# The residual of a gated graph network moved from feature layout to token layout, and the split of the next group's h0 moved ahead

## The edit

A third copy of the input is loaded, `x_res`, in token layout (512 KB a group, 32 loads). The last state is read back without the input, and `add_x` becomes one VectorE addition of 128x1024 elements at the end of slots 1 and 2, ahead of the layer norm's statistics, writing `y`; statistics and normalisation then read `y` in order, no longer `ytok` with its columns interleaved. Before, it was two additions of 128x512 inside `begin` of slots 5 and 0. h0 is not needed after the first step any more: the next group's loads are issued in slots 2 and 3, behind their swaps, and `x_res` in slots 3 and 4; `out` is stored in slots 4 and 5 instead of 3 and 4. `split_h0` goes, and one `feed` makes the parts of the next slot's state, whichever step that is, in the place where later steps had it: on ScalarE behind the copies of u, on VectorE behind `begin`. The first iteration does this too, and one more iteration is written out ahead of the loop on VectorE.

```diff
@@ -60,6 +59,7 @@
         ytok = [sb(f"ytok{s}", [P, GB, P, C]) for s in range(STREAMS)]
         back = [nc.dram_tensor(f"back{s}", (GB, NQ, Q, NQ, Q * C), F32, kind="Internal").ap()
                 for s in range(STREAMS)]
+        x_res = [sb(f"x_res{s}", [P, GB, D]) for s in range(STREAMS)]
         h0 = [sb(f"h0_{s}", [P, C, TOK]) for s in range(STREAMS)]
         h = [sb(f"h{s}", [P, C, TOK]) for s in range(STREAMS)]
         feat = [sb(f"feat{s}", [P, 2, C, TOK], F32R) for s in range(STREAMS)]
...
@@ -143,7 +142,8 @@
             return i * (C * SLOTS) + (C * k + c + 1)
 
         def by_fed(i, k, c):
-            return i * (C * REG) + (C * k + c + 1)
+
+            return i * (C * SLOTS) + (C * k + c + 1)
 
         def by_group(i, s, each=1):
             return i * (STREAMS * each) + each * (s + 1)
@@ -185,6 +185,12 @@
             def load_h0(i, s):
                 sp.dma_start(h0[s][:, :, :], x_feat[i * STREAMS + s].rearrange("p (c t) -> p c t", c=C)
                              ).then_inc(h0_loaded[s], 16)
+
+            def load_x_res(i, s, first):
+                if not first:
+                    sp.wait_ge(y_summed, by_group(i - 1, s))
+                sp.dma_start(x_res[s][:, :, :], x_tok[i * STREAMS + s].rearrange("p (b d) -> p b d", b=GB)
+                             ).then_inc(x_res_in[s], 16)
 
             def store_y(i, s):
                 sp.wait_ge(norm_done, by_group(i, s))
@@ -209,19 +215,16 @@
                 q = before(i, k)
                 if q:
                     swap(q)
-                if k == 0 and not first:
-                    sp.wait_ge(h_done, by_slot(i - 1, SLOTS - 1, C - 1))
-                    load_h0(i, 1)
                 if k < STREAMS and not last:
                     sp.wait_ge(a_done, by_slot(i, k, C - 1))
                     load_x(i + 1, k)
-                if k == 3 and not first:
-                    store_y(i - 1, 0)
-                if k == 4 and not first:
-                    store_y(i - 1, 1)
-                if k == SLOTS - 1 and not last:
-                    sp.wait_ge(h_done, by_slot(i, SLOTS - 2, C - 1))
-                    load_h0(i + 1, 0)
+                if k in (2, 3) and not last:
+                    sp.wait_ge(h_done, by_slot(i, k - 2, C - 1))
+                    load_h0(i + 1, k - 2)
+                if k in (3, 4):
+                    load_x_res(i, k - 3, first)
+                if k in (4, 5) and not first:
+                    store_y(i - 1, k - 4)
 
             sp.dma_start(adj[:, :], adj_t).then_inc(adj_in, 16)
             load_x(0, 0)
@@ -268,13 +271,10 @@
                     mm.then_inc(a_done, 1)
 
             def slot(i, k, first, last):
-                s, t = where(k)
+                s, _ = where(k)
                 start_up = first and k == 0
 
-                if t == 0:
-                    pe.wait_ge(h0_lo_done, by_group(i, s, C))
-                else:
-                    pe.wait_ge(feat_lo_done, by_fed(i, k - STREAMS, 1))
+                pe.wait_ge(feat_lo_done, by_fed(i, k, C - 1))
                 if start_up:
                     pe.wait_ge(w_ready, 1)
                 for o in range(C):
@@ -343,21 +343,22 @@
                     act.wait_ge(a_done, by_slot(i, k, c))
                     nc.scalar.activation(a[:, 0, c, :], ps_a[:, c, :], ACT.Copy).then_inc(a_hi_done, 1)
 
-            def split_h0(i, s):
-                act.wait_ge(h0_loaded[s], i * 16 + 16)
-                for c in range(C):
-                    nc.scalar.activation(feat[s][:, 0, c, :], h0[s][:, c, :], ACT.Copy).then_inc(h0_hi_done, 1)
+            def feed(i, k, c):
+
+                s, t = where(k)
+                if t == 0:
+                    act.wait_ge(h0_loaded[s], i * 16 + 16)
+                else:
+                    act.wait_ge(h_done, by_slot(i, k - STREAMS, c))
+                nc.scalar.activation(feat[s][:, 0, c, :], h_of(k)[:, c, :], ACT.Copy).then_inc(feat_hi_done, 1)
 
             def slot(i, k, first, last):
                 q = before(i, k)
                 for o in range(C):
                     act.wait_ge(u_done, by_slot(i, k, o))
                     nc.scalar.activation(u[:, o, :], ps_r[:, o, :], ACT.Copy).then_inc(u_copied, 1)
-                    if q and where(q[1])[1] < T - 1:
-                        qs, _ = where(q[1])
-                        act.wait_ge(h_done, by_slot(*q, o))
-                        nc.scalar.activation(feat[qs][:, 0, o, :], h[qs][:, o, :], ACT.Copy
-                                             ).then_inc(feat_hi_done, 1)
+                    if not (last and k == SLOTS - 1):
+                        feed(*after(i, k), o)
                 if q:
                     act.wait_ge(rh_lo_done, by_slot(*q, 1))
                 for o in range(C):
@@ -371,10 +372,6 @@
                     act.wait_ge(z_added, by_slot(i, k, o))
                     nc.scalar.activation(z[:, o, :], ps_z[:, o, :], ACT.Sigmoid,
                                          bias=gate_bias[:, 0, o:o + 1]).then_inc(z_sig, 1)
-                if k == SLOTS - 1 and not last:
-                    split_h0(i + 1, 0)
-                if k == 0:
-                    split_h0(i, 1)
                 tanh(i, k)
                 if not (last and k == SLOTS - 1):
                     split_a(*after(i, k))
@@ -387,7 +384,8 @@
             act.wait_ge(ident_zero, 1)
 
             nc.scalar.activation(table_first[:, :], zero[:, :], ACT.Sigmoid)
-            split_h0(0, 0)
+            for c in range(C):
+                feed(0, 0, c)
             split_a(0, 0)
             act.wait_ge(bias_ready, 1)
             for k in range(SLOTS):
@@ -397,13 +395,6 @@
                     slot(i, k, False, False)
             for k in range(SLOTS):
                 slot(ITERS - 1, k, False, True)
-
-            act.wait_ge(stored[1], (ITERS - 1) * 16)
-            for j in range(2):
-                act.wait_ge(end_t_done, j + 1)
-                half = slice(GB // 2 * j, GB // 2 * (j + 1))
-                nc.scalar.activation(y[1][:, half, :], ps_a[:, j, :].rearrange("p (b d) -> p b d", d=D),
-                                     ACT.Copy).then_inc(end_y_copied, 1)
 
         @block.vector
         def _(dve):
@@ -425,10 +416,10 @@
                 link(nc.vector.tensor_copy(wt[name][:, 0, :, :], w[:, 0:C, :]))
                 lo(wt[name][:, 1, :, :], w[:, 0:C, :], wt[name][:, 0, :, :]).then_inc(w_ready, 1)
 
-            def split_h0(i, s):
-                for c in range(C):
-                    dve.wait_ge(h0_hi_done, by_group(i, s, C) - (C - 1 - c))
-                    lo(feat[s][:, 1, c, :], h0[s][:, c, :], feat[s][:, 0, c, :]).then_inc(h0_lo_done, 1)
+            def feed(i, k, c):
+                s, _ = where(k)
+                dve.wait_ge(feat_hi_done, by_fed(i, k, c))
+                lo(feat[s][:, 1, c, :], h_of(k)[:, c, :], feat[s][:, 0, c, :]).then_inc(feat_lo_done, 1)
 
             def split_a(i, k, c):
                 dve.wait_ge(a_hi_done, by_slot(i, k, c))
@@ -449,16 +440,9 @@
 
             def new_h(q, c):
                 qi, qk = q
-                s, t = where(qk)
+                s, _ = where(qk)
                 dve.wait_ge(step_done, by_slot(qi, qk, c))
-                ins = nc.vector.tensor_tensor(h[s][:, c, :], cand[:, c, :], h_of(qk)[:, c, :], ALU.add)
-                ins.then_inc(last_h if t == T - 1 else h_done, 1)
-
-            def add_x(q, c):
-                qi, qk = q
-                s, _ = where(qk)
-                dve.wait_ge(last_h, by_group(qi, s, C) - (C - 1 - c))
-                nc.vector.tensor_tensor(h[s][:, c, :], h[s][:, c, :], h0[s][:, c, :], ALU.add
+                nc.vector.tensor_tensor(h[s][:, c, :], cand[:, c, :], h_of(qk)[:, c, :], ALU.add
                                         ).then_inc(h_done, 1)
 
             def turn(q, c):
@@ -474,11 +458,18 @@
                                     h[s][:, c, :].rearrange("p (n f) -> p n f", f=Q)
                                     ).then_inc(turn_done, 1)
 
+            def add_x(i, s):
+                dve.wait_ge(ytok_in[s], ytok_in_by(i))
+                dve.wait_ge(x_res_in[s], i * 16 + 16)
+                nc.vector.tensor_tensor(y[s].rearrange("p b (c d) -> p b c d", c=C),
+                                        ytok[s].rearrange("p b d c -> p b c d"),
+                                        x_res[s].rearrange("p b (c d) -> p b c d", c=C), ALU.add
+                                        ).then_inc(y_summed, 1)
+
             def norm_stats(i, s):
-                dve.wait_ge(ytok_in[s], ytok_in_by(i))
+                dve.wait_ge(y_summed, by_group(i, s))
                 for b in range(GB):
-                    ins = nc.vector.bn_stats(stats[s][:, b, :],
-                                             ytok[s][:, b, :, :].rearrange("p d c -> p (d c)"))
+                    ins = nc.vector.bn_stats(stats[s][:, b, :], y[s][:, b, :])
                 ins.then_inc(stats_done, 1)
 
             def mean_and_var(i, s):
```

(68 more changed lines are left out.)

## The program it belongs to

```python
def _layernorm(x, axis=-1, eps=1e-05): ...
    # (x - mean) / sqrt(var + eps)

def gnn(x, adj):                     # x: (128, 128, 256), adj: (128, 128); T = 3
    h = x
    for _ in range(3):
        a = einsum('nm,bmd->bnd', adj, h)
        av = concatenate([a, a], axis=-1)
        z = sigmoid(lin(av, w3) + lin(h, u3))
        r = sigmoid(lin(av, w4) + lin(h, u3))
        hv = tanh(lin(av, w5) + lin(r * h, u5))
        h = (1 - z) * h + z * hv
    return h

out = _layernorm(x + gnn(x, adj))    # over the last axis, 256
```

## The kernel as it stood

| what | value |
|---|---|
| median of three runs | 1642.87 us (1640.35 to 1644.2) |
| the profiled execution: its own time | 1644.51 us |
| its span in the trace | 1642.7 us |
| mean granted TensorE clock | 0.986 of full |
| TensorE matmuls busy | 1556.4 us, 95% |
| VectorE busy | 1207.1 us, 73% |
| ScalarE busy | 831.7 us, 51% |
| DMA of the program (queue q1) | 150.57 MB, 32.9% of 16 engines |
| chain that ended last, by engine | PE 57%, DVE 15%, DMA 14%, issue 7%, SPq 3%, ACT 2% |
| of it, DMA into h from x_feat | 8% |

### Its profile

One profiled execution on the slowest core, in us unless ns is written; L12 is line 12 of the kernel. 1 busy time (PEld: TensorE's weight loads), 2 busy tenths in 40 slices (PEclk: granted clock), 3 DMA queues, 4 the chain that ended last, 5 costly groups with the idle time before them and its releaser, 6 DMA issues.

```text
span 1642.7 us, 21213 instructions
## 1 busy us (share of the span) xinstructions
PE 1556.4 (95%) x7304; PEld 1270.3 (77%) x7304; DVE 1207.1 (73%) x2190; ACT 831.7 (51%) x1348; POOL 60.0 (4%) x73
## 2 busy tenths in 40 slices
PE   8999999999899999989999999999999989999996
PEld 6877878788787787878778787787877878778774
DVE  6767778687776867767777677776777867677676
ACT  4545445454554554545555454554545545455453
POOL 0001000000000000000000000000000000000000
PEclk9999999999999999999999999999999999999998
DMA  4232333323333333333233332423333242333322
GB/s 155 65 89 78 113 92 87 105 77 102 89 102 89 85 94 99 92 89 95 83 107 84 94 97 77 115 77 104 88 89 102 89 107 77 97 89 97 82 78 77
DMA packets 265651, 152.40 MB, mean 93 GB/s; under 512 B 203936, under 2 KB 252704, under 8 KB 265632
## 3 DMA queue, kind: packets, MB, share of 16 engines
q1 hardware_dynamic: 264912, 150.57, 32.9%
q10 hardware_dynamic: 720, 1.58, 0.3%
HBM read 85.53 MB, written 66.58 MB: 93 GB/s over the span
## 4 chain that ended last, share of the span: by engine, by line
PE 57%; DVE 15%; DMA 14%; issue 7%; SPq 3%; ACT 2%; DVEq 0%; POOL 0%; POOLq 0%
PE ps_c L250 21%; PE ps_r L250 20%; PE ps_z L250 11%; DMA h<-x_feat 8%; PE ps_a L267 6%; DMA back<-turned 6%; SPq L204 3%; DVE cand L447 3%; DVE turned L473 3%; DVE cand L441 2%; DVE a L411 2%; DVE h L454 2%; DVE h L461 1%; ACT feat L349 1%; DVE feat L411 1%
## 5 line engine op out<-in xcount | busy, mean ns | idle before, releaser
L250 PE MATMUL ps_r<-a,w_parts 128*128 128x512 f32 x1152 | 302.1, 413 | 49.0 <-DVE a L411 49.0
L250 PEld LDWEIGHTS ps_r<-a,w_parts 128*128 128x128 f32 x1152 | 221.0, 195 | 118.9 <-issue 39.2
L250 PE MATMUL ps_r<-feat,u_parts 128*128 128x512 f32 x1152 | 293.6, 404 | 14.6 <-DVE feat L411 14.2
L250 PE MATMUL ps_z<-a,w_parts 128*128 128x512 f32 x1152 | 285.5, 396 | 0.0
L250 PE MATMUL ps_c<-a,w_parts 128*128 128x512 f32 x1152 | 284.4, 395 | 0.0
L250 PE MATMUL ps_c<-rh,u_parts 128*128 128x512 f32 x1152 | 284.1, 395 | 0.0
L441 DVE TENSOR_TENSOR cand<-cand,h 128x512 f32<-128x512 f32 x190 | 130.8, 688 | 175.1 <-ACT cand L338 175.1
L250 PEld LDWEIGHTS ps_z<-a,w_parts 128*128 128x128 f32 x1152 | 217.6, 189 | 53.7
L250 PEld LDWEIGHTS ps_r<-feat,u_parts 128*128 128x128 f32 x1152 | 210.1, 189 | 62.4 <-issue 11.6
L250 PEld LDWEIGHTS ps_c<-a,w_parts 128*128 128x128 f32 x1152 | 215.9, 187 | 52.9
L250 PEld LDWEIGHTS ps_c<-rh,u_parts 128*128 128x128 f32 x1152 | 215.9, 187 | 52.9
(11 more groups left out here) (41 smaller groups left out, 1115.8 us busy)
## 6 DMA issues: line engine op xcount, KB each, us to landing
back<-turned SPq DMA_DIRECT2D x95, 512.0 KB, 2.9
tok<-back SPq DMA_DIRECT2D x256, 128.0 KB, 3.2
x_in<-x_tok SPq DMA_DIRECT2D x32, 512.0 KB, 4.7
out<-y SPq DMA_DIRECT2D x32, 512.0 KB, 2.6
h<-x_feat SPq DMA_DIRECT2D x31, 512.0 KB, 4.5
ytok<-back SPq DMA_DIRECT2D x124, 128.0 KB, 3.2
raw_w<-w_t SPq DMA_DIRECT2D x2, 512.0 KB, 7.7
raw_u<-u_t ACTq DMA_DIRECT2D x2, 256.0 KB, 7.3
```

What stands on the lines that cost most here:

```text
L250: last = pe.matmul(ps[:, o, :], wt[name][:, w, c, o * P:(o + 1) * P], parts[:, d, c, :], start=begin and c == 0 and n == 0, stop=end and c ...
```

## Timing with the edit

Run time went down by 5.5%.

The kernel after the change takes 1551.55 us (median of four runs, 1550.91 to 1551.95) against 1643.02 us of the kernel before in the same comparison: a ratio of 0.9445, with a 95% interval of 0.9429 to 0.9461.

A forecast was written before the change was run, and what follows sets the result against it. TensorE was taken to bound the kernel; 1643 less 75 us of stops at the turns plus 3 us of added costs gave about 1570 us, with a range of 1556 to 1598 us.

The forecast's parts named there:

- The cause: Around the iteration's turn: h0's load (4.68 us) begins only behind the swap, delaying ScalarE's split, VectorE's split and next `begin`.
- The size: TensorE's stops at the turns: gain at least 63.2 us of idle time, at most 93 us; 75 us taken.
- The surplus is matmuls at a lower clock: TensorE behind the stops: slower-clocked matmuls make up what the gain has beyond 63.2 us, up to 93 us.
- The two additions: Slots 5 and 0: two additions on the path, replaced by the addition of 128x1024 in slots 1 and 2.
- The costs that were added in: Tail: token addition costs about 1 us net; first slot: ScalarE waits earlier for stream 1's h0, 1 to 2 us.
- VectorE's gap of 2.66 us: Slots 1 and 2, behind the statistics: idle time into which the 128x1024 addition, about 1.4 us, falls.
- The strongest way to the slow side: Slots 2 to 4: h0 and x_res loads delay the token state, 2.6 us lost in each; about 1685 us.

## Afterwards

### Why the gain was seen and its size was missed

**The cause was named rightly.** The prediction held that the load of h0, issued only behind the swap (the state's way through HBM), made ScalarE's split late, that VectorE stood in line behind it, and that TensorE then waited for the low part of the next aggregation. The late load is the main cause: with the early load alone, the additions and splits left where they were, the kernel took 1556.11 us against 1642.05 us before. That is 85.9 us, of the 91.5 us (1643.02 to 1551.55 us) that the whole change brought. The load itself did not get faster (4.5 us in both kernels); it is now issued two to three slots ahead. The Trainium skill, page "DMA: Bandwidth & Descriptors", section "Rules for kernel authors", gives this as a rule: issue a DMA early, compute, and wait on its semaphore late. The trace agrees: a load of the same 4.5 us no longer stops TensorE in the loop. One link was not in the prediction: ScalarE's tanh, which VectorE needs next, stood behind ScalarE's split too, and in the turn that was read it came 3.22 us late, about as late as VectorE (3.34 us).

**The size was the step that failed.** The prediction bounded the gain by 63.2 us, TensorE's waits for the two splits, and by 93 us, 6.2 us at each of 15 turns (a turn being the passage from slot 4 of an iteration to slot 2 of the next), and took 75 us. This term of the sum was too small. The kernel before lost 92.6 us, just short of the upper bound: its slots began 1600.30 us apart from first to last, and 95 slots without a stop take 1507.65 us; 90 us of it were lost at the turns, 6.0 us each on average. The distance at the one turn that was read was nearly true of all, and counting slots to the end of the run would have shown it. The range left the upper bound out as well: 1643 - 93 + 3 is 1553 us, and its lower end was 1556. The waits were also read as about two an iteration, where their row counts are 31 and 20, over three a turn. What 75 us left out can be read from two turns of the kernel before, slots 0 and 1 of each (the stop stands in brackets):

```profile
107.33 3.06 PE L250 MATMUL ps_r<-feat,u_parts 128*128 128x512 f32 x12 [0.47 <-DVE feat L411]
112.32 3.07 PE L250 MATMUL ps_r<-a,w_parts 128*128 128x512 f32 x12 [1.93 <-DVE a L411]
...
126.67 3.07 PE L250 MATMUL ps_r<-feat,u_parts 128*128 128x512 f32 x12 [1.11 <-DVE feat L411]
131.15 3.07 PE L250 MATMUL ps_r<-a,w_parts 128*128 128x512 f32 x12 [1.41 <-DVE a L411]
```

```profile
208.91 3.06 PE L250 MATMUL ps_r<-feat,u_parts 128*128 128x512 f32 x12 [0.83 <-DVE feat L411]
213.98 4.61 PE L250 MATMUL ps_r<-a,w_parts 128*128 128x512 f32 x12 [2.01 <-DVE a L411]
...
228.53 3.05 PE L250 MATMUL ps_r<-feat,u_parts 128*128 128x512 f32 x12
232.59 3.06 PE L250 MATMUL ps_r<-a,w_parts 128*128 128x512 f32 x12 [1.00 <-DVE a L411]
```

The first turn shows 4.92 us of waits at full clock, the second 3.84 us and 1.55 us more for twelve matmuls at a lower clock; by the starts of their slots they lost 5.9 and 6.2 us. On average the six turns at full clock lost 5.6 us and the nine with a slowed group 6.2 us: the lower clock added 0.6 us to a turn, not 1.55. Summed over the run, waits (63.2 us) and slow matmuls (about 14 us, in nine turns) give 77 us; the other 15 us are in neither. In part they are lost overlap: without a stop the next gate starts some 0.16 us before the modelled end of the last one, and at a stop it can't; over the 51 stops this makes 8.6 us. Another 1.0 us is in the first slot; the remainder wasn't put down to single rows.

**What gives the loss is how late VectorE comes, not the sum of TensorE's waits.** A late load made VectorE 3.34 us late, twice a turn, and the slack before TensorE has to wait is about 0.43 us: 2 x 3.34 - 0.43 = 6.25 us in the turn that was measured, which lost 6.2 us. Over all turns the two latenesses were 3.01 and 3.41 us on average, which gives 6.0 us, and 6.0 us were lost. That such a sum comes out in the run where it is read is no test of it, since VectorE's next step is paced by TensorE again on both sides of a turn; the test is a kernel where it was forecast. With stream 0's load alone early, stream 1's late load cost 42.7 us over both early, 2.85 us a turn, where 3.34 - 0.43 = 2.9 was expected. With stream 1's alone early, stream 0's cost 53.9 us, of which 12.4 us are twelve matmuls at a lower clock in each of eight turns. With the residual alone moved, which lets the swap and the load behind it start sooner, VectorE was 2.60 and 2.00 us late, and the kernel took 1615.29 us, 4.3 us a turn above the kernel after, where 2.60 + 2.00 - 0.43 is 4.2.

**"The surplus is matmuls at a lower clock" was about half right.** They make up 14 of the 29 us by which the loss exceeds the waits.

**The two additions.** The prediction had them on the path in slots 5 and 0. They were, but mainly through the swap that they held up: moved alone, with the loads left late, they brought 26.8 us (1642.05 to 1615.29 us). Together with the early load they add little: the kernel after is about 5 us faster than the one with the early load alone (spans 1549.1 and 1554.6 us). Most of it lies in slots 5 and 0, where with the early load alone TensorE's first matmuls on a came 0.26 us a turn late; how it divides between the additions and the earlier place of the split was not tried.

**The costs that were added in were not there.** 3 us were set aside for tail and start; the tail took the same (32.06 us from the last slot's start before, 32.01 after), and the first slot began 0.45 us sooner and took 16.40 instead of 16.88 us. The addition of 128x1024 took 1.22 us and fell into VectorE's gap of 2.66 us in slots 1 and 2, as forecast.

**The strongest way to the slow side did not come.** The prediction feared that the new loads would delay the token state, at about 1685 us. With 16.8 MB more to load behind the swaps, the read-back of the token state took 3.2 us per piece in both kernels, and TensorE did not wait for it once.

TensorE's busy time misleads here: at 95% of the span it leaves at most 86 us to gain, and the span fell by 93.6 us. The sum for the same 7304 matmuls shrank by 30.6 us, while weight loads went from 1270.3 to 1261.6 us. The Trainium skill says on the page "Perfetto Trace Analysis", section "Identifying the Most-Contended Engine", that the busy share of matmuls is not a good measure of how close a kernel is to the roofline, and names the busy share of weight loads as one to use instead. The trace agrees: that share was 77% before, which left room for the 93.6 us, and is 81% after.

### What to carry to other kernels

Where an engine that runs in order waits for a load, look at how late its next step begins against an undisturbed period, and take that lateness, less the slack, times the number of occurrences: read at one turn here it gave 15 times 6.25, about 94 us, for both loads, where 92.6 us were lost and the waits of the bounding engine fell short by a third. In advance it gave 43.5 us for one load: stream 1's alone cost 42.7 us, and stream 0's alone 53.9 us, as a lower clock behind the stops came on top. Count periods over the whole run before choosing between the sum of the waits and the distance measured at one place. What keeps a buffer occupied late (here a residual read at the end of a group) can cost more than the work it does, and here a second copy of the input (the queue at 39.2% of the 16 engines instead of 32.9%) cost nothing that showed.

### What was not expected of the hardware

The clock did not fall after every stop of the same length: in the kernel with stream 1's load early, stops of 1.96 us left it at full in some turns, and in eight others twelve matmuls took 4.6 us instead of 3.05, with 0.83 of the full clock granted over 10 us, part of it at the 1.2 GHz level. Behind the stops of the kernel with stream 0's load early, which were at most 1.4 us, no group of twelve in the loop was slowed. With two late loads a turn the lower clock cost 0.6 us a time (5.6 us a turn on average without it, 6.2 us with it), as TensorE then waited less in the slot after it, 1.1 us on average against 2.2; with one late load it cost nearly its full 1.55 us (3.0 us a turn without it, 4.5 us with it).
